# Scores of the first attention from high and low parts of queries and keys, on each head's own 32 rows

## What was changed

Queries and keys are each written as a high part (rounded to the type fp32r) and a low part (the rest, in fp32r too). A head's score is three one-pass products, high by high, high by low and low by high, accumulated in PSUM, each over the head's own 32 rows, so the masked queries are gone. The keys get one padding column, so a product has 360 columns. GpSimd, which made the masked queries, now splits each group of keys (a cast and a subtraction, the low part in the place of the staged keys). VectorE splits the queries: for the first sequence the first group at once and the others beside it, for the second all four groups at heads 12 and 13. The key transposes of the second sequence come one head earlier (heads 11 to 14). The centred queries are made without the buffer `raw`, and the second sequence's queries lie where weights lay.

```diff
     VORDER, ROW = (0, 2, 1), 96
     with ExitStack() as ctx:
         sb, bank, sem = tools(nc, ctx, "a0")
+        with ExitStack() as queries_after_keys:
+            q1_hi, q1_lo = (queries_after_keys.enter_context(nc.sbuf_tensor(f"a0_q1_{part}", [P, NG, S], FP32)) for part in ("hi", "lo"))
         wk, wv, kn = sb("wk", [P, CT, D]), sb("wv", [P, CT, D]), sb("kn", [KR, KT, D])
         wq_flat, wd_flat = sb("wq", [P, DT * D]), sb("wd", [P, CT * 2 * D])
         wq, wd = wq_flat[:, :].rearrange("p (t n) -> p t n", t=DT), wd_flat[:, :].rearrange("p (t n) -> p t n", t=CT)
...
         kd_own = wd_flat[:, 1536:2048].rearrange("p (g j k) -> p g j k", j=G, k=ND)
         vd_own = sb("vd_own", [P, NG, G * HD0])
         xn, xnT = sb("xn", [S, D]), sb("xnT", [P, DT, S])
-        raw, cen, sq = sb("raw", [S, D]), sb("cen", [P, KT + 1, D]), sb("sq", [P, 2, D])
+        cen, sq = sb("cen", [P, KT + 1, D]), sb("sq", [P, 2, D])
         raw_d = sb("raw_d", [DR, D])
         nmean, msq, rstd = sb("nmean", [P, KT + 1, H]), sb("msq", [P, KT + 1, H]), sb("rstd", [P, KT + 1, H])
         row_mean, mean_d, msq_d, rstd_d = sb("row_mean", [ROW + 1, H])[ROW:ROW + 1, :], sb("mean_d", [DR, H]), sb("msq_d", [DR, H]), sb("rstd_d", [DR, H])
         qn = sb("qn", [S, D])
-        keysT, qT = sb("keysT", [P, NG, NM]), sb("qT", [P, H, S])
+        NK = NM + 1
+        keysT_hi = sb("keysT_hi", [P, NG, NK])
+        with nc.sbuf_tensor("a0_keys_staged", [P, NG, NK], FP32) as keys_staged:
+            pass
+        keysT = keysT_hi, sb("keysT_lo", [P, NG, NK])
+        qT = [(sb("q_hi", [P, NG, S]), sb("q_lo", [P, NG, S])), (q1_hi, q1_lo)]
         vals = sb("vals", [KR, B, KT, D])
         probs, probsT_flat = sb("probs", [S, 4, KV]), sb("probsT", [KR, 2 * KT * G * S])
         probsT = probsT_flat[:, :].rearrange("p (i t g s) -> p i t g s", i=2, t=KT, g=G)
...
         units, trs = sem("units"), sem("trs")
         proj_out = [sem("proj0_out"), sem("proj1_out")]
         q_cen, squared, msqs, rooted, inverted, normed = (sem(n) for n in ("q_cen", "squared", "msqs", "rooted", "inverted", "normed"))
-        keys_ready, q_affine, q_ready = (sem(n) for n in ("keys_ready", "q_affine", "q_ready"))
-        Q_AFFINE, Q_FIRST = (1, 3), 2
+        keys_affine, keys_ready, q_ready = (sem(n) for n in ("keys_affine", "keys_ready", "q_ready"))
+        Q_AFFINE, Q_HI, Q_LO = (1, 6), ({0: 2, 1: 4}, {0: 7}), ({0: 3, 1: 5}, {0: 8})
         scores, maxes, exps, rsums, pts, pt_done, pvs, o_done, oT_ready = (sem(n) for n in (
             "scores", "maxes", "exps", "rsums", "pts", "pt_done", "pvs", "o_done", "oT_ready"))
         wos, xn_ready, x_biased, x_done = (sem(n) for n in ("wos", "xn_ready", "x_biased", "x_done"))
...
         unit_rows = [KR, KR, KR, S]
         bias_products = (1, sbank[1], S), (2, obank, DR), (0, sbank[0], P)
         KEYS, TOKENS, QUERIES, VALUES = ((4, 5, 6), (12, 13, 14)), (7, 15), (8, 17), ((9, 10, 11), (16, 18, 19))
-        CHUNKS_T, QUERIES_T = ((1, 2, 3, 4), (7, 8, 9, 10)), (5, 6)
+        CHUNKS_T, QUERIES_T = ((1, 2, 3, 4), (6, 8, 9, 10)), (5, 7)
 
         def nth(k, b):
 
...
                 pool.wait_ge(normed, LAST_ROOT)
                 pool.tensor_tensor(by_head(raw_d[:, :]), by_head(raw_d[:, :]), rstd_d[:, :].unsqueeze(2).broadcast_to([DR, H, HD0]), ALU.mult).then_inc(normed, 1)
 
-            def queries(c, b):
-
-                pool.wait_ge(q_affine, Q_AFFINE[b])
-                if b:
-                    pool.wait_ge(scores, (b - 1) * H + G * c + G)
-                pool.tensor_tensor(qT[:, G * c:G * c + G, :], q_all[:, b, c, :].unsqueeze(1).broadcast_to([P, G, S]),
-                                   head_rows[:, :].unsqueeze(2).broadcast_to([P, G, S]), ALU.mult).then_inc(q_ready, 1)
+            def split_keys(c, b):
+
+                i = b * NG + c
+                pool.wait_ge(keys_affine, i + 1)
+                pool.tensor_copy(keysT[0][:, c, 0:NM].bitcast(FP32R), keys_staged[:, c, 0:NM]).then_inc(keys_ready, 1)
+                pool.wait_ge(keys_ready, 2 * i + 1)
+                pool.tensor_tensor(keysT[1][:, c, 0:NM].bitcast(FP32R), keys_staged[:, c, 0:NM], keysT[0][:, c, 0:NM], ALU.subtract).then_inc(keys_ready, 1)
 
             tnorm.root_of(pool, 0)
             for k in range(KT + 1):
                 normalise(k, 0)
-            for c in range(1, NG):
-                queries(c, 0)
+            for c in range(NG):
+                split_keys(c, 0)
 
             for b in range(B):
                 for h in range(H):
...
                         pool.tensor_tensor(x_all[:, b, :], x_all[:, b, :], bo[:, :], ALU.add).then_inc(x_biased, 1)
                     if not ahead and h == 0:
                         normalise_last_keys()
-                    if ahead and h >= 12:
-                        queries(h - 12, b + 1)
+                    if ahead and 11 <= h < 11 + NG:
+                        split_keys(h - 11, b + 1)
 
             for n, ((rows, hi, lo), arrived, g) in enumerate(((pre.wk, pre.wk_in, 0), (pre.wq, pre.wq_in, 0), (pre.wk, pre.wk_in, 1), (pre.wq, pre.wq_in, 1))):
                 pool.wait_ge(arrived[g], 16)
...
             def chunk(c, b):
 
                 act.wait_ge(trs, CHUNKS_T[b][c])
-                act.activation(keysT[:, c, :], chunk_bank(c, b)[:, 0:NM], ACT.Identity, bias=kb, scale=kw).then_inc(keys_ready, 1)
+                act.activation(keys_staged[:, c, 0:NM], chunk_bank(c, b)[:, 0:NM], ACT.Identity, bias=kb, scale=kw).then_inc(keys_affine, 1)
 
             def exp(n):
 
...
                         if h == 5:
                             act.wait_ge(d_by_dve, D_CENTRED)
                             act.activation(sq_d[:, :], raw_d[:, :], ACT.Square, scale=HD0 ** -0.5).then_inc(d_by_act, 1)
-                        if h >= 12:
-                            chunk(h - 12, b + 1)
+                        if 11 <= h < 11 + NG:
+                            chunk(h - 11, b + 1)
                     else:
                         if h == 3:
                             act.wait_ge(d_by_pe, D_KEYS_T)
...
                     dve.tensor_tensor(cen[0:rows, k, :], proj[k % 2][0:rows, :], bk[0:rows, :], ALU.add).then_inc(proj_out[k % 2], 1)
                     return
                 dve.wait_ge(units, QUERIES[b])
-                dve.tensor_tensor(raw[:, :], proj[1][0:S, :], bq[0:S, :], ALU.add).then_inc(proj_out[1], 1)
-                dve.wait_ge(proj_out[1], proj_use(b, 3))
-                link(dve.tensor_reduce(nmean[0:S, KT, :], by_head(raw[:, :]), AXX, ALU.add))
-                link(dve.tensor_scalar(nmean[0:S, KT, :], nmean[0:S, KT, :], -1.0 / HD0, None, ALU.mult))
                 if b:
                     dve.wait_ge(normed, nth(KT, b - 1))
-                dve.tensor_tensor(by_head(cen[0:S, KT, :]), by_head(raw[:, :]), nmean[0:S, KT, :].unsqueeze(2).broadcast_to([S, H, HD0]),
+                dve.tensor_tensor(cen[0:S, KT, :], proj[1][0:S, :], bq[0:S, :], ALU.add).then_inc(proj_out[1], 1)
+                dve.wait_ge(proj_out[1], proj_use(b, 3))
+                link(dve.tensor_reduce(nmean[0:S, KT, :], by_head(cen[0:S, KT, :]), AXX, ALU.add))
+                link(dve.tensor_scalar(nmean[0:S, KT, :], nmean[0:S, KT, :], -1.0 / HD0, None, ALU.mult))
+                dve.tensor_tensor(by_head(cen[0:S, KT, :]), by_head(cen[0:S, KT, :]), nmean[0:S, KT, :].unsqueeze(2).broadcast_to([S, H, HD0]),
                                   ALU.add).then_inc(q_cen, 1)
 
             def queries_out(b):
 
                 dve.wait_ge(trs, QUERIES_T[b])
                 dve.tensor_scalar(q_all[:, b, :, :], queries_bank(b)[:, 0:NG * S].rearrange("p (g s) -> p g s", g=NG), qw, qb,
-                                  ALU.mult, ALU.add).then_inc(q_affine, 1)
+                                  ALU.mult, ALU.add).then_inc(q_ready, 1)
+
+            def queries_hi(b, groups, part):
+
+                dve.wait_ge(q_ready, Q_AFFINE[b])
+                dve.tensor_copy(qT[b][0][:, groups, :].bitcast(FP32R), q_all[:, b, groups, :]).then_inc(q_ready, 1)
+
+            def queries_lo(b, groups, part):
+
+                dve.wait_ge(q_ready, Q_HI[b][part])
+                dve.tensor_tensor(qT[b][1][:, groups, :].bitcast(FP32R), q_all[:, b, groups, :], qT[b][0][:, groups, :], ALU.subtract).then_inc(q_ready, 1)
+
+            def pad_keys():
+
+                dve.wait_ge(set_up, 3)
+                for part in keysT:
+                    dve.tensor_scalar(part[:, :, NM:NK].bitcast(FP32R), ident[:, 0:1].unsqueeze(1).broadcast_to([P, NG, 1]), 0.0, None, ALU.mult)
 
             def max_(n):
 
...
                                       v_cols[:, groups:NG].unsqueeze(2).broadcast_to([P, NG - groups, S]), ALU.add).then_inc(d_by_dve, 1)
 
             dve.memset(rows_wide[0:ROW, :], 0.0).then_inc(rows_loaded, 1)
+            pad_keys()
             centre_key_bias()
             columns_set()
             for c in range(CT):
...
             variances(KT, 0)
             invert(KT)
```

(38 more changed lines are left out.)

## The program it belongs to

```python
def _ln(t, w, b):
    m = jnp.mean(t, axis=-1, keepdims=True)
    v = jnp.var(t, axis=-1, keepdims=True)
    return (t - m) * jax.lax.rsqrt(v + EPS) * w + b

def _attn(q, k, v):
    s = jnp.einsum('bhqd,bhkd->bhqk', q, k) * SCALE
    p = jax.nn.softmax(s, axis=-1)
    return jnp.einsum('bhqk,bhkd->bhqd', p, v)
...
q = _ln((x @ Wq + bq).reshape(b, s1, H, HD), qn_w, qn_b)
kv = jnp.concatenate([y_main @ Wk + bk, y_main @ Wv + bv], axis=-1)
...
k = _ln(kv[..., :HD], kn_w, kn_b)
v = kv[..., HD:]
...
ctx = _attn(qT, k.transpose(0, 2, 1, 3), v.transpose(0, 2, 1, 3))
...
x = x + _L0_xattn_ref(_layernorm(x, axis=-1), ctx_1024, ...)
x = x + _L0_ffn_ref(_layernorm(x, axis=-1), ...)
x = x + _L1_xattn_ref(_layernorm(x, axis=-1), ctx_1024, ...)
x = x + _L1_ffn_ref(_layernorm(x, axis=-1), ...)
```

## Where the time went without the edit

| what | value |
|---|---|
| time, median of 3 runs (lowest to highest) | 360.85 us (360.15 to 363.15) |
| the profiled execution's own time | 360.09 us |
| its span, slowest core (all cores) | 358.3 us (355.8 to 358.3) |
| busy: PE, PEld, DVE | 343.0, 269.0, 233.2 us |
| busy: ACT, POOL | 198.4, 129.4 us |
| granted TensorE clock, mean | 1.000 on six cores, 0.997 and 0.995 on two |
| 31.4 to 63.3 us: PE, DVE, ACT, POOL busy | 31.3, 20.4, 17.5, 19.1 us |
| 63.3 to 73.1 us: PE, DVE, ACT, POOL busy | 9.5, 4.5, 8.2, 9.4 us |
| 80 to 98 us: PE, DVE, ACT, POOL busy | 17.4, 11.2, 10.5, 13.3 us |

### Profiler output for the unedited kernel

How to read it: one execution, slowest core, us unless ns; L and a number is a source line. 1 busy time by engine, 2 the same in 40 slices (tenths; PEclk the granted TensorE clock), 3 DMA queues, 4 the chain that set the end, 5 groups by cost and what they waited for, 6 DMA issues and landing times. The chain is left out here.

```text
span 358.3 us, 6166 instructions; the slowest of 8 cores (355.8 to 358.3 us)
## 1 busy us (share of the span) xinstructions
PE 343.0 (96%) x2163; PEld 269.0 (75%) x2163; DVE 233.2 (65%) x523; ACT 198.4 (55%) x650; POOL 129.4 (36%) x168
## 2 busy tenths in 40 slices
PE   8999999999999997999999999999999999999996
PEld 3635555677557776788888788787888889999974
DVE  5575657457575877769665996658675277997600
ACT  2246456867467787676545875567353262674300
POOL 2035394999413544214473661223002034400000
PEclk9999999999999999999999999999999999999999
DMA  7999960000000028005510030103069554000000
GB/s 173 304 238 295 211 107 2 1 2 2 2 1 3 0 71 281 2 0 113 182 61 0 4 115 4 57 0 102 18 191 302 198 167 152 0 2 1 2 26 26
DMA packets 16772, 30.60 MB, mean 85 GB/s; under 512 B 4531, under 2 KB 5171, under 8 KB 16742
## 3 DMA queue, kind: packets, MB, share of 16 engines
q1 hardware_dynamic: 16308, 30.04, 29.3%
q10 hardware_dynamic: 434, 0.18, 0.3%
HBM read 29.75 MB, written 0.46 MB: 84 GB/s over the span
## 5 line engine op out<-in xcount | busy, mean ns | idle before, releaser
L1182 POOL TENSOR_TENSOR a_msq<-a_msq,a_eps 125x4 f32<-125x4 f32 (+1 forms) x32 | 12.6, 393 | 79.5 <-ACT a_squares L1221 79.4
L1184 POOL TENSOR_TENSOR a_root<-a_msq,neg_half 125x4 f32<-125x4 f32 (+1 forms) x32 | 34.9, 1092 | 2.5
L1221 ACT ACTIVATE a_squares<-a_proj 125x128 bf16<-125x128 f32 (+1 forms) x112 | 29.5, 287 | 7.1 <-PE a_proj L1624 5.7
L1429 DVE TENSOR_TENSOR a_probsT_lo<-a_pt,a_probsT_hi 125x336 fp32r<-125x336 f32 x28 | 14.0, 500 | 20.6 <-ACT a_probsT_hi L1252 20.5
L1252 ACT ACTIVATE a_probsT_hi<-a_pt 125x336 fp32r<-125x336 f32 x28 | 13.1, 470 | 20.3 <-PE a_m L1624 20.3
L1221 ACT ACTIVATION_READ_ACCUMULATOR a_squares<-a_proj 125x1 f32 (+1 forms) x112 | 24.3, 219 | 0.0
L1398 DVE TENSOR_TENSOR a_kn<-a_proj,a_root 125x512 f32<-125x512 f32 (+1 forms) x26 | 17.9, 690 | 9.2 <-POOL a_root L1184 8.9
L1243 ACT ACTIVATE a_probs<-a_s,a_nmax 112x375 f32<-112x375 f32 x30 | 17.7, 589 | 5.6 <-DVE a_nmax L1417 5.6
L1682 PE MATMUL a_t<-ident,a_kn 125*128 125x125 f32 (+1 forms) x116 | 17.2, 270 | 3.1 <-DVE a_kn L1398 1.9
L1236 ACT ACTIVATE a_keysT_hi<-a_t 128x500 fp32r<-128x500 f32 x22 | 13.5, 614 | 8.6 <-PE a_t L1682 8.5
L1624 PE MATMUL a_proj<-pre_kq_wk_hi,pre_context_ctxT_hi 128*125 128x512 f32 x42 | 18.0, 428 | 0.0
(11 more groups left out here) (494 smaller groups left out, 1117.8 us busy)
## 6 DMA issues: line engine op xcount, KB each, us to landing
pre_wq_loaded<-in_L_xattn_Wq SPq DMA_DIRECT2D x4, 1024.0 KB, 10.8
a_wo_loaded<-in_L_xattn_Wo SPq DMA_DIRECT2D x4, 1024.0 KB, 8.4
pre_late_w_gate_loaded<-in_L_ffn_W_gate SPq DMA_DIRECT2D x1, 2752.0 KB, 15.6
pre_late_w_up_loaded<-in_L_ffn_W_up SPq DMA_DIRECT2D x1, 2752.0 KB, 23.2
f_w_down_loaded<-in_L_ffn_W_down SPq DMA_DIRECT2D x1, 2560.0 KB, 12.3
pre_wk_loaded<-in_L_xattn_Wk SPq DMA_DIRECT2D x4, 512.0 KB, 8.4
a_wv<-in_L_xattn_Wv SPq DMA_DIRECT2D x4, 512.0 KB, 5.1
a_wq<-in_L_xattn_Wq SPq DMA_DIRECT2D x1, 1024.0 KB, 10.8
```

What stands on the lines that cost most here:

```text
L1184: pool.tensor_tensor(root[0:rows, m % 4, :], msq[0:rows, m % 4, :], neg_half[0:rows, :].broadcast_to([rows, G]), ALU.pow).then_inc(roots, 1)
L1221: ins = act.activation(squares[0:rows, m % 4, cols], unit_bank(m)[0:rows, cols], ACT.Square, scale=SCALE, accum_out=msq[0:rows, m % 4, j:j ...
L1429: dve.tensor_tensor(probsT[1][:, :, n % G, :].bitcast(FP32R), pt_bank(n)[0:KR, 0:KT * S].rearrange("p (t s) -> p t s", t=KT), probsT[0][:, ...
```

## Measured

Change in run time: +6.3%.

The kernel after takes 384.39 us (median of 4, 383.94 to 384.65) beside 360.83 us for the kernel before (median of 4): a ratio of 1.063, interval 1.0585 to 1.0675. It is 6.3% slower, 23.6 us, where 358.4 was predicted. On the chip some executions of every kernel are disturbed, with a lower clock on part of the cores; ratios are of undisturbed ones alone.

What follows compares the result with a forecast made beforehand. TensorE was taken to set the pace for most heads of the first attention. 3.5 us freed, less 0.6 around the change of sequence and 0.5 waiting on GpSimd, gave 2.4 us less: 358.4 us, between 356.7 and 360.6.

Steps and rivals of the forecast that it cites:

- The pace follows the columns and not the rows: Score products on TensorE: 32 rows instead of 128 gain nothing more; three products of 360 columns take about 0.50 us.
- The drain at each change of shape: TensorE, 32-row matmuls between transposes on 112: 0.15 us per head; with the GpSimd wait, the kernel ends at about 362.5 us.
- Three one-pass products free 0.11 us a head: Each score on TensorE: 0.61 us falls to about 0.50, freeing 3.5 us over 32 heads.
- Some of it is lost around the change of sequence: Around the change of sequence, ScalarE nearly full: for five or six heads the saving becomes a longer wait, 0.6 us lost.
- The 0.82 us that TensorE was said to wait there already: Change of sequence, kernel before: TensorE already waits for ScalarE, 0.82 us before one set of transposes.
- GpSimd's cast and subtraction of a key group: Splitting 359 key columns on GpSimd: 0.82 us for the subtraction plus a cast, by estimate 1.2 us per group.
- The scaling of the last 16 keys: Behind the last group's split: GpSimd about 1 us later, TensorE some 2 us earlier, so a wait of about 0.5 us.
- The start of the first score hardly moves: Start of the first score: claimed to stay almost where it was, with no loss in the sum.

## Afterwards

### Why the prediction was wrong: the 32 rows took TensorE's clock away

The main cause: the scores that use only the 32 rows of their head let TensorE's clock fall from 2.4 to 1.2 GHz, in the stretch where no projections run beside them. From 73 to 117 us it was granted 0.50, where the kernel before had 1.00 throughout, and the kernel took 384.39 us instead of 360.83. With the same products, splits and waits over all 128 rows (unmasked, so that each score sums four heads) the clock stayed and the kernel was level with the one before (ratio 1.0024, interval 0.999 to 1.0059). With the float32 score of the kernel before put on 32 rows, and nothing else changed, the clock fell and the ratio was 1.0877. And with four full-height products added ahead of each of 22 scores the clock stayed and the ratio was 1.0489, less than the 1.063 of the change, in spite of some 14 us of added work.

Of the 6.3%, 0.8 points (2.9 us) are there with 32 rows in the first sequence alone, at full clock, and 0.24 of these with no score on 32 rows at all. The other 5.5 points, about 20 us, come with 32 rows in the second sequence, and most of them are the half clock. Two estimates say so. The kernel with the four added products took 380.56 us in the median; less their 14 us that is 366.5, or 18 us under the kernel after. And a turn of one score and its transposes took 0.81 us on 128 rows, 1.02 on 32 rows at full clock (1.84 us with the four added products, less their 0.82) and 2.07 on 32 rows at half clock: 0.21 us for the narrow rows and 1.05 for the clock.

- "The pace follows the columns and not the rows": this is the step that failed, twice over. For the clock it was not asked at all what the narrower products would do to it; the loss was put at nothing, and it was about 18 us. TensorE was 9.90 of 10 us busy ahead of the fall and 25.00 of 25 behind it, so a full engine was no sign of a safe one. And at full clock, too, the narrow rows cost time, as the next point shows.
- The drain at each change of shape, between products on 32 rows and transposes on 112, was held to be the strongest way to lose, at 0.15 us a head and 362.5 us in all. It is real and larger. From one projection to the next, with a score and its transposes between them, the turn took 2.65 us before, 2.91 after, 3.03 with the float32 score on 32 rows and 2.55 with three products on 128 rows. So 32 rows cost 0.36 to 0.38 us in such a turn, and 0.21 in a turn without a projection. The Trainium skill, "TensorEngine Tiling (Array Packing)", Key Properties, says that changing the tiling mode drains the engine; the trace agrees, in that the time is lost around the change of shape. The way down that was named ended 22 us short of the result.
- "Three one-pass products free 0.11 us a head": right. 2.65 less 2.55 us is 0.10 on 128 rows, and 3.03 less 2.91 is 0.12 on 32.
- "Some of it is lost around the change of sequence": right in place, too small in size. The 0.82 us that TensorE was said to wait there already was the pause of its weight loads; the matmuls paused 0.27 us. With the products on 128 rows the pauses of TensorE for ScalarE grew from 0.9 to 1.4 us in all between 60 and 105 us, near the 0.6 that was forecast. GpSimd's cast and subtraction of a key group took 0.48 and 0.95 us (1.43, where 1.2 was estimated), eight times. The scaling of the last 16 keys ended 2.6 us later (74.61 instead of 72.00, with the products on 128 rows), where about 1 was forecast. TensorE waited 1.07 us for it, where 0.5 was forecast, and 0.96 us for a masking on VectorE that took 2.79 us instead of 0.69, having begun just after an instruction on GpSimd. The Trainium skill, "GPSIMD Engine Reference", Specifications, says that the two engines share their way to SBUF and contend when a VectorE instruction has two SBUF inputs, as this one has; the trace agrees.
- "The start of the first score hardly moves": wrong by 0.6 us. It started at 32.04 instead of 31.42 us. The cast of 112 columns began while a GpSimd subtraction ran and ended just behind it, after 0.69 us; the cast of 336 columns began 0.03 us ahead of the next subtraction and took 0.32. Timeline of the kernel after:

```profile
30.39 0.95 POOL L347 TENSOR_TENSOR a_keysT_lo<-a_keys_staged,a_keysT_hi 128x359 fp32r<-128x359 f32 x1
...
30.72 0.69 DVE L565 CAST a_q_hi<-a_q_all 128x112 fp32r<-128x112 f32 x1
31.45 0.45 DVE L570 TENSOR_TENSOR a_q_lo<-a_q_all,a_q_hi 128x112 fp32r<-128x112 f32 x1
31.82 0.32 DVE L565 CAST a_q_hi<-a_q_all 128x336 fp32r<-128x336 f32 x1
31.85 1.11 POOL L347 TENSOR_TENSOR a_keysT_lo<-a_keys_staged,a_keysT_hi 128x359 fp32r<-128x359 f32 x1
```

These last losses explain why even the products on 128 rows, 0.10 us shorter a head, left the kernel where it was: about 3.2 us won over 32 heads, 0.6, 1.07, 0.96 and some 0.5 us of them seen to go, and the rest not followed up.

What stays open: the clock may follow the rows in use, or the pauses around the changes of shape, which the busy time does not show. The 32 rows bring both, and no run had one without the other. One full-height product ahead of each score kept the clock on three cores and lost it on five, so how little would have been enough was not settled either.

### What to carry to other kernels

Before narrowing a matmul to fewer rows, look at what else TensorE does in that stretch. Here, where little but narrow products and transposes was left, the clock went to half with the engine busy throughout, and its work took about twice as long (3.62 us for four matmuls that took 1.88). Read the granted clock by stretch beside the busy times, since the busy share hides it. And price the change of shape on both sides of the product. Issuing products of one shape together may save it; beyond the first three scores no run tried that.

### What the runs showed of the hardware that was not expected

- TensorE's clock fell with hardly any idle time before it: 9.90 of 10 us busy at full clock from 63 to 73 us, then 25.00 of 25 us busy at a granted 0.50 from 75 to 100 us, with products on 32 rows, transposes and matmuls of 32 output columns. It rose again with float32 matmuls of 512 columns on 128 rows.
- Rows that hold zeros did as well for the clock as others. In the kernel before, the mask leaves 96 of the 128 rows of a score's queries at zero, and the clock stayed at 1.00; the same float32 score on the 32 rows alone lost it (0.50 from 75 to 100 us).
- A masking of 128x512 on VectorE, which reads two operands in SBUF, took 0.69 us when it began 0.02 us ahead of a GpSimd instruction (kernel before), and that GpSimd cast of 2048 columns then took 2.42 us, where the next such cast took 1.89. When it began during a GpSimd instruction it ended 0.54 to 0.55 us behind that one's end, in all four traces looked at: after 2.79 us with the products on 128 rows, 2.80 with the second sequence's alone on 128 rows, 2.28 in the kernel after and 1.63 with the four added products. The one that began second seems to have waited for the other; the ends of GpSimd instructions are rough in a trace.
- Scores of different heads on different rows ran side by side when they were issued one behind another. In the kernel after, the products of the first three scores (banks a_s twice and a_w) lie over each other:

```profile
32.04 0.42 PE L849 MATMUL a_s<-a_keysT_hi,a_q_hi 32*112 32x360 f32 x2 [0.41 <-DVE a_q_lo L570]
32.06 0.41 PE L849 MATMUL a_w<-a_keysT_hi,a_q_hi 32*112 32x360 f32 x1
...
32.43 0.36 PE L849 MATMUL a_s<-a_keysT_hi,a_q_lo 32*112 32x360 f32 x2
32.48 0.32 PE L849 MATMUL a_w<-a_keysT_hi,a_q_lo 32*112 32x360 f32 x1
32.73 1.98 PE L790 MATMUL a_proj<-a_wk,pre_ctxT_loaded 128*125 128x512 f32 x4
```

  Three scores took 0.69 us, from 32.04 to 32.73, where one alone takes 0.67 (40.46 to 41.13). The Trainium skill, "TensorEngine Tiling (Array Packing)", Key Properties, says that different tiles can load weights and multiply in parallel; the trace agrees. All later scores stood between transposes and gained nothing from it.
